# Row-sum division of a graph propagation layer: from the adjacency's free axis to per-partition scales, with reordered queues

## The edit

The adjacency is divided by the row sum of the node on the partitions (`row_inv` along m) instead of that of the node along the free axis. With r the row sums and D = diag(1/r), the hops of the kernel before multiply by D adj. Since (D adj)^j h = D (adj D)^j (r h), h is now first multiplied by r (`h_scale`, one product with the layer norm's rstd), the hops multiply by adj D, and the last hop's result is scaled by 1/r per partition (`row_inv`) as `w0h` is added to it; the k0 term takes that r back out (`h0_scale` = k0 / r). The four transposes and the VectorE product of each group go; a GpSimd product (`scaled_adjacency`), the small `scale_h` and `h0_scale`, and pieces by graph in `multiple(k, 0)` and `hop(k, 3)` come. The queues of TensorE, ScalarE, VectorE and GpSimd are written in another order throughout; the diff shows of them the part around the third layer of groups 2 and 3.

```diff
--- before.py
+++ after.py
-        row_sum, row_inv = (sb(n, [P, GROUPS, G]) for n in ("row_sum", "row_inv"))
+        row_sum, row_inv, h_scale, h0_scale = (sb(n, [P, GROUPS, G]) for n in (
+            "row_sum", "row_inv", "h_scale", "h0_scale"))
...
-        def normal_at(k):
-            return factor_points[:, :, k].rearrange("p f s n -> p f (s n)")
-
-        def in_halves(ap):
-            return ap.rearrange("p (f s) n -> p f (s n)", f=2)
+        def by_pair(ap):
+            return ap.rearrange("p (f s) n -> p f s n", f=2)
...
-            def spread_inverse(k):
-                until(pe, "tz", k)
-                pe.wait_ge(sem["row_inv"], 2 * (k + 1))
-                for g in range(G):
-                    last = pe.transpose(bank_b(k)[:, g, :], row_inv[:, k, g:g + 1].to_broadcast([P, P]), ident[:])
-                last.then_inc(sem["inv_ps"], 1)
-
             def y1_t(k):
-                until(pe, "at_n", k)
                 until(pe, "y1", k)
...
             def hop(k, n):
                 until(pe, ("ht", "t2", "t1")[n - 1], k)
+                if n == 1:
+                    until(pe, "at_n", k)
                 if n == 2:
...
-            gate_x(3, R_GATE); gate_nmp(3, R_GATE); gate_conv(3, R_GATE); gate_x(3, Z_GATE); gate_nmp(3, Z_GATE)
-            gate_conv(3, Z_GATE); gate_nmp(3, N_GATE); gate_conv(3, N_GATE); spread_inverse(3); hop(2, 1)
-            gather3(0); gather3(1); y1_t(3); hop(2, 2); prop_in(3); hop(2, 3); hop(3, 1); hidden3(0, 1)
-            hidden3(0, 0); hop(3, 2); down3(0, 0); hop(3, 3); down3(0, 1); hidden3(1, 0); gather3(2); hidden3(1, 1)
-            down3(1, 0); down3(1, 1); hidden3(2, 1); hidden3(2, 0); last_gather3(3, 0); last_gather3(3, 1)
-            down3(2, 0); down3(2, 1); last_hidden3(3, 0, 0); last_hidden3(3, 0, 1); last_hidden3(3, 1, 0)
-            last_down3(3, 0); last_hidden3(3, 1, 1); last_down3(3, 1); keep_clock_late(0, 0); keep_clock_late(0, 1)
...
+            gate_x(3, R_GATE); gate_nmp(3, R_GATE); prop_in(2); gate_x(3, Z_GATE); y1_t(2); gate_conv(3, R_GATE)
+            gate_nmp(3, Z_GATE); gate_conv(3, Z_GATE); gate_nmp(3, N_GATE); gate_conv(3, N_GATE); gather3(0)
+            gather3(1); hop(2, 1); y1_t(3); hop(2, 2); prop_in(3); hop(2, 3); hop(3, 1); hidden3(0, 1); hidden3(0, 0)
+            hop(3, 2); hidden3(1, 0); hop(3, 3); hidden3(1, 1); down3(0, 0); down3(0, 1); gather3(2); down3(1, 0)
+            down3(1, 1); hidden3(2, 0); hidden3(2, 1); last_gather3(3, 0); last_gather3(3, 1); down3(2, 0)
+            down3(2, 1); last_hidden3(3, 0, 0); last_hidden3(3, 0, 1); last_hidden3(3, 1, 0); last_hidden3(3, 1, 1)
+            last_down3(3, 0); last_down3(3, 1); keep_clock_late(1, 0); keep_clock_late(1, 1); keep_clock_late(1, 2)
+            keep_clock_late(0, 0); keep_clock_late(0, 1); keep_clock_late(0, 2)
...
-                    nc.scalar.activation(to, tile("ht", k), ACT.Identity, bias=column("prop_b"),
-                                         scale=column("prop_k", 0)).then_inc(sem["w0h"], 1)
+                    act.wait_ge(sem["row_inv"], 3 * (k + 1))
+                    for g in range(G):
+                        last = nc.scalar.activation(to[:, g, :], tile("ht", k)[:, g, :], ACT.Identity,
+                                                    bias=column("prop_b"), scale=h0_scale[:, k, g:g + 1])
+                    last.then_inc(sem["w0h"], 1)
...
-            nmp_high(3); hidden_n(3); conv_high(3); gate_r(3); apply2(0); apply2(1); gate_z(3); three_z(3)
-            gate_n(3); multiple(2, 1); multiple(2, 2); apply1(2); multiple(2, 0); agg3(0); agg3(1); multiple(3, 2)
-            apply1(3); multiple(3, 1); hidden3(0, 0); hidden3(0, 1); multiple(3, 0); apply2(2); hidden3(1, 0)
-            agg3(2); hidden3(1, 1); apply2(3); hidden3(2, 0); hidden3(2, 1); last_agg3(3, 0); last_agg3(3, 1)
...
+            apply2(0); gate_z(3); apply2(1); three_z(3); gate_n(3); multiple(2, 2); apply1(2); agg3(0); multiple(2, 1)
+            agg3(1); multiple(2, 0); multiple(3, 2); apply1(3); multiple(3, 1); multiple(3, 0); hidden3(0, 1)
+            hidden3(0, 0); apply2(2); hidden3(1, 0); hidden3(1, 1); agg3(2); apply2(3); hidden3(2, 0); hidden3(2, 1)
...
-            def normal_adjacency(k):
-                until(dve, "inv_ps", k)
-                dve.wait_ge(at_in[k], 16 * loads_of[k])
-                V.tensor_tensor(normal_at(k), in_halves(bank_b(k)), in_halves(tile("at", k)), ALU.mult
-                                ).then_inc(sem["at_n"], 1)
+            def scale_h(k):
+                until(dve, "r1", k)
+                dve.wait_ge(sem["row_inv"], 3 * (k + 1))
+                V.tensor_tensor(h_scale[:, k], rstd[1][:, k], row_sum[:, k], ALU.mult).then_inc(sem["h_scale"], 1)
 
             def scaled_h(k):
                 until(dve, "in_ps", k)
-                until(dve, "r1", k)
-                V.tensor_tensor(tile("ht", k), bank_a(k), rstd[1][:, k].unsqueeze(2).to_broadcast([P, G, P]), ALU.mult
+                until(dve, "h_scale", k)
+                V.tensor_tensor(tile("ht", k), bank_a(k), h_scale[:, k].unsqueeze(2).to_broadcast([P, G, P]), ALU.mult
...
                 if n == 1:
                     V.scalar_tensor_tensor(out=to, in0=psum, scalar=column("prop_k", 3), in1=tile("w2h", k),
                                            op0=ALU.mult, op1=ALU.add).then_inc(sem["t2"], 1)
+                elif n == 2:
+                    V.tensor_tensor(to, psum, tile("w1h", k), ALU.add).then_inc(sem["t1"], 1)
                 else:
-                    V.tensor_tensor(to, psum, tile(("w1h", "w0h")[n - 2], k), ALU.add
-                                    ).then_inc(sem[("t1", "prop")[n - 2]], 1)
+                    for g in range(G):
+                        last = V.scalar_tensor_tensor(out=to[:, g, :], in0=psum[:, g, :],
+                                                      scalar=row_inv[:, k, g:g + 1], in1=tile("w0h", k)[:, g, :],
+                                                      op0=ALU.mult, op1=ALU.add)
+                    last.then_inc(sem["prop"], 1)
...
             def row_inverse(k):
                 until(dve, "row_sum", k)
                 V.tensor_scalar(row_sum[:, k], row_sum[:, k], ROW_SUM_EPS, None, ALU.add).then_inc(sem["row_inv"], 1)
-                dve.wait_ge(sem["row_inv"], 2 * k + 1)
+                dve.wait_ge(sem["row_inv"], 3 * k + 1)
                 V.reciprocal(row_inv[:, k], row_sum[:, k]).then_inc(sem["row_inv"], 1)
+                dve.wait_ge(sem["row_inv"], 3 * k + 2)
+                V.tensor_scalar(h0_scale[:, k], row_inv[:, k], column("prop_k", 0), None, ALU.mult
+                                ).then_inc(sem["row_inv"], 1)
...
-            minus_mean(2, 1); scaled_h(2); apply2(0); apply2(1); gate_v(3); normal_adjacency(3); twice_n(3)
-            twice_y1(3); hop(2, 1); stats1(3); moments(3, 1); hop(2, 2); agg3(0); scaled_h(3); hop(2, 3)
-            minus_mean(3, 1); leaky_relu(2); hop(3, 1); stats2(2); moments(2, 2); hop(3, 2); agg3(1)
-            minus_mean(2, 2); apply2(2); hop(3, 3); leaky_relu(3); residual3(0); stats3(0); stats2(3); moments(3, 2)
...
+            minus_mean(1, 2); apply2(0); minus_mean(2, 1); apply2(1); gate_v(3); scale_h(2); scaled_h(2); twice_n(3)
+            twice_y1(3); hop(2, 1); stats1(3); moments(3, 1); hop(2, 2); agg3(0); scale_h(3); scaled_h(3)
+            minus_mean(3, 1); hop(2, 3); hop(3, 1); leaky_relu(2); agg3(1); hop(3, 2); stats2(2); moments(2, 2)
+            hop(3, 3); minus_mean(2, 2); leaky_relu(3); apply2(2); residual3(0); stats2(3); moments(3, 2); agg3(2)
...
+            def scaled_adjacency(k):
+                until(pool, "left", k)
+                until(pool, "right_own", k)
+                pool.wait_ge(sem["row_inv"], 3 * (k + 1))
+                pool.wait_ge(at_in[k], 16 * loads_of[k])
+                Q.tensor_tensor(factor_points[:, :, k], by_pair(tile("at", k)), by_pair(
+                    row_inv[:, k].unsqueeze(2).to_broadcast([P, G, P])), ALU.mult).then_inc(sem["at_n"], 1)
...
-            twice_x(0); edge_weights(2); add_odd(2); twice_x(1); norm(0, 1); norm(1, 1); edge_weights(3); twice_x(2)
-            residual2(0); residual2(1); add_odd(3); norm(0, 2); norm(1, 2); add_eps3(0); add_eps3(1); norm(2, 1)
-            twice_x(3); norm(3, 1); add_eps3(2); residual2(2); norm(2, 2); residual2(3); add_eps3(3); norm(3, 2)
...
+            norm(3, 0); edge_weights(0); add_odd(1); edge_weights(1); scaled_adjacency(0); twice_x(0); shifted_x1(2)
+            edge_weights(2); norm(0, 1); add_odd(2); scaled_adjacency(1); twice_x(1); norm(1, 1); edge_weights(3)
+            shifted_x1(3); add_eps3(0); residual2(0); norm(0, 2); twice_x(2); add_odd(3); residual2(1)
+            scaled_adjacency(2); scaled_adjacency(3); norm(1, 2); norm(2, 1); add_eps3(1); twice_x(3); norm(3, 1)
+            residual2(2); add_eps3(2); norm(2, 2); residual2(3); add_eps3(3); norm(3, 2); norm(0, 3); norm(1, 3)
```

(88 more changed lines are left out.)

30 lines of the change are left out of this document (7 added, 23 removed).

## The program it belongs to

```python
h_trans = jnp.einsum('bni,oi->bno', h, W)
row_sum = adj.sum(axis=2, keepdims=True) + EPS
adj_norm = adj / row_sum
curr = h_trans
out = conv_w[0] * curr
for k in range(1, 4):
    curr = jnp.einsum('bnm,bmo->bno', adj_norm, curr)
    out = out + conv_w[k] * curr
out = out + conv_b[0]
out = jnp.where(out >= 0, out, 0.2 * out)
# around it: x = layernorm(x + out)
```

## The kernel as it stood

| what | value |
|---|---|
| time, median of 3 runs | 173.28 us (172.9 to 173.3) |
| span of the profiled execution | 169.3 us (its cores 168.6 to 169.3 us) |
| TensorE products busy | 163.7 us, 97% of the span |
| TensorE weight loads busy | 151.2 us, 89% |
| VectorE busy | 125.9 us, 74% |
| ScalarE busy | 101.5 us, 60% |
| GpSimd busy | 69.0 us, 41% |
| granted TensorE clock | 0.998 to 1.000 on all cores |
| chain that ended last | TensorE 83%, DMA 5%, VectorE 4%, ScalarE 3% |

### Its profile

One profiled execution on the slowest core, in us unless ns is written; L12 is line 12 of the kernel. 1 busy time (PEld: TensorE's weight loads), 2 busy tenths in 40 slices (PEclk: granted clock), 3 DMA queues, 4 the chain that ended last, 5 costly groups with the idle time before them and its releaser, 6 DMA issues.

```text
span 169.3 us, 3425 instructions; the slowest of 8 cores (168.6 to 169.3 us)
## 1 busy us (share of the span) xinstructions
PE 163.7 (97%) x1214; PEld 151.2 (89%) x1214; DVE 125.9 (74%) x372; ACT 101.5 (60%) x212; POOL 69.0 (41%) x71
## 2 busy tenths in 40 slices
PE   7898999999999999999999999999999998999992
PEld 7898888989999999999889999998999887898992
DVE  0267999998988976116397488573998889899892
ACT  3145759999884754573846640499213586945762
POOL 1265069991420620742003191212589234348231
DMA  6799922100000000000000000000000000000113
GB/s 152 189 290 329 278 95 66 54 12 0 0 4 0 0 4 2 0 4 0 0 0 0 4 2 0 4 0 2 2 4 0 0 0 0 4 0 0 60 70 124
DMA packets 5057, 7.42 MB, mean 44 GB/s; under 512 B 688, under 2 KB 2736, under 8 KB 5040
## 3 DMA queue, kind: packets, MB, share of 16 engines
q1 hardware_dynamic: 4320, 6.72, 13.2%
q10 hardware_dynamic: 720, 0.48, 1.0%
HBM read 6.15 MB, written 1.05 MB: 43 GB/s over the span
## 4 chain that ended last, share of the span: by engine, by line
PE 83%; DMA 5%; DVE 4%; ACT 3%; SPq 2%; issue 1%; POOL 1%; ACTq 0%; DVEq 0%
PE banks L225 17%; PE banks L226 16%; PE banks L227 16%; PE banks L231 12%; PE banks L338 9%; DMA work<-in_x 5%; PE banks L541 3%; PE banks L383 2%; PE banks L366 1%; PE banks L348 1%; PE banks L322 1%; ACT work L760 1%; SPq L252 1%; PE banks L315 1%; PE banks L475 1%; PE banks L482 1%
## 5 line engine op out<-in xcount | busy, mean ns | idle before, releaser
L1310 POOL TENSOR_TENSOR rstd<-ve,minus_half 128x4 f32<-128x4 f32 x15 | 16.0, 1069 | 26.4 <-DVE ve L922 26.0
L236 ACT ACTIVATE halves<-banks 128x512 fp32r<-128x512 f32 (+1 forms) x17 | 9.5, 572 | 12.6 <-PE banks L231 11.0
L338 PEld LDWEIGHTS banks<-w,work 128*128 128x128 f32 x128 | 15.2, 192 | 0.7 <-issue 0.2
L338 PE MATMUL banks<-w,work 128*128 128x128 f32 x128 | 15.7, 276 | 0.0
L225 PE MATMUL banks<-halves,wt_hi 128*128 128x512 f32 x36 | 14.7, 410 | 0.0
L227 PE MATMUL banks<-halves,wt_lo 128*128 128x512 f32 x36 | 14.1, 391 | 0.0
L226 PE MATMUL banks<-halves,wt_hi 128*128 128x512 f32 x36 | 14.0, 390 | 0.0
L1342 POOL TENSOR_TENSOR work<-work 128x512 f32<-128x512 f32 x4 | 5.1, 1283 | 21.3 <-ACT work L708 21.3
L231 PEld LDWEIGHTS banks<-work,factor_points 128*128 128x128 f32 x96 | 11.9, 191 | 1.8 <-DVE work L1079 0.9
L231 PE MATMUL banks<-work,factor_points 128*128 128x128 f32 x96 | 12.9, 279 | 0.5 <-ACT work L760 0.4
L1348 POOL TENSOR_TENSOR work<-work 128x512 f32<-128x512 f32 x4 | 5.1, 1282 | 17.6 <-ACT work L743 17.6
(11 more groups left out here) (215 smaller groups left out, 517.9 us busy)
## 6 DMA issues: line engine op xcount, KB each, us to landing
work<-in_at SPq DMA_DIRECT2D x4, 256.0 KB, 7.0
ad<-in_ad SPq DMA_DIRECT2D x4, 256.0 KB, 6.6
work<-in_x SPq DMA_DIRECT2D x3, 256.0 KB, 7.7
out<-work SPq DMA_DIRECT2D x3, 256.0 KB, 2.2
factor_points<-in_even_taps SPq DMA_DIRECT2D x1, 576.0 KB, 8.5
work<-in_odd_taps SPq DMA_DIRECT2D x1, 512.0 KB, 9.5
work<-in_products_ih SPq DMA_DIRECT2D x1, 384.0 KB, 9.1
w<-in_w SPq DMA_DIRECT2D x1, 256.0 KB, 8.8
```

The costliest lines, as they stand in the source:

```text
L236: return nc.scalar.activation(to, from_, ACT.Copy)
L338: last = pe.matmul(bank_b(k)[:, g, :], tile(("hn0", "hn1", "hn2", "hn3")[c], k)[:, g, :], w2[:, c, :], start=(c == 0 and g == 0), stop=(c ...
L1310: return Q.tensor_tensor(to, base, minus_half[:], ALU.pow)
```

## Timing with the edit

Slower: a run takes 3.5% more time than it did.

The kernel after takes 179.21 us (median of four executions, 179.08 to 179.35) against 173.19 us for the kernel before on the same chip: a ratio of 1.0351, 95% interval 1.0336 to 1.0366. It is slower by 3.5%, 6.0 us, where 171.8 us was forecast. In some executions the cores of one die were granted a lower clock and the time was some per cent longer; times and ratios here are of the others alone.

A forecast was written before the change was run, and what follows sets the result against it. TensorE was taken to bound the kernel: 173.3 us less 1.76 us for the removed transposes plus 0.3 us given back made 171.8 us, with a range of 170.6 to 173.2 us.

The forecast's parts named there:

- TensorE sets the time: Whole kernel: TensorE, busy 97% of the span and 83% of the wait chain, turns removed work into time almost one for one.
- The transposes' worth as TensorE's work: Sixteen transposes spreading the inverse row sums leave TensorE's queue: 0.88 + 0.44 + 0.44 = 1.76 us gained.
- The 0.44 us of it: Last group's four transposes, off the chain: gained because group 2's second hop is released some 0.6 us sooner.
- The new order's cost: Rewritten queues: only small queueing effects, counted with the last group's third hop in the 0.3 us given back.
- the 0.3 us that it gave back: Allowance added to the time for the last group's third hop and small queueing effects of the new order.
- Most of it is hidden, since no engine is near full: Work added on GpSimd, VectorE and ScalarE runs beside TensorE and mostly costs no time; 0.3 us given back.
- The transposes' worth in time: Removing the sixteen transposes shortens the kernel's time by 1.76 us, before 0.3 us is given back.
- the third hop as 0.67 us more: Last group's third hop on VectorE: four pieces, 1.36 us, replace one 0.69 us addition, with little to hide the extra.
- a new link that was called tiny: VectorE's new small scaling `scale_h`, one of two scalings called tiny and given no size of their own.
- The strongest way to the other side: Two GpSimd products, 2.57 us, ahead of groups 1 and 2's norms stall TensorE: 174.1 us; chance of slower overall 0.11.

The follow-up runs named there:

- the padding: Kernel after with GpSimd's element-wise steps cut to one graph of four, each also doing an unread 128x4 power: 172.44 us, ratio 1.0083.

## Looking back

### Why the prediction was wrong

It forecast 171.8 us from three steps: TensorE sets the time; the sixteen transposes taken from it are worth 1.76 us; what is added elsewhere is hidden but for 0.3 us. The kernel took 179.2 us against 173.2 us. The main cause is the new order of the queues, under which operations of VectorE are held until operations of GpSimd are over, and TensorE waits for them.

1. **The transposes' worth as TensorE's work: right.** Counted at undisturbed intervals, TensorE's own work fell from 154.7 to 153.0 us, by 1.7 us. The 0.44 us of it that was to come onto the path by an earlier release of the second hop of group 2 was not measured apart.

2. **The new order's cost: the step that failed.** The prediction took the rewritten queues for small effects within the 0.3 us that it gave back. They are the main cause: the old arithmetic in the new order took 4.2% more than the kernel before (1.0399 to 1.0443), the whole change 3.5%, and the new arithmetic in the old order only 0.75%. By the spans of the slowest core, 169.1 us before, these are 7.3, 8.3 and 1.4 us.

3. **How the order costs it: VectorE's operations held up by GpSimd's.** An operation of VectorE that reads two inputs from SBUF (the cores' on-chip memory), or scales one that lies in SBUF, and starts while a product or sum of GpSimd on 128x256 or 128x512 numbers runs, was held until that was over: a small step of group 2's second layer norm (`minus_mean(2, 1)`), 4 numbers per partition with a median of 152 ns, took 1.23 us, from 0.06 us after GpSimd's `add_eps3(1)` began until 0.02 us after its end; the normalisation `apply2(1)` then met GpSimd's `twice_x(3)`, and TensorE stood 1.95 us. On core 0 VectorE's operations were so lengthened by 9.8 us in 15 cases, against 2.8 us in 6 before, and TensorE's waits rose from 10.4 to 18.5 us; the old arithmetic in the new order had 9.4 us in 14 cases. With three quarters of GpSimd's element-wise work left out, the kernel after came to 0.9989 of the kernel before and the kernel before, so cut, to 0.9976: the loss was gone. With each cut step lengthened again by a power of 128x4 numbers, which kept GpSimd busy for 79 us instead of 72 us but held VectorE up for only 0.5 us, the ratio was 1.0083. Of the 3.6 points between 0.9989 and 1.0351, the length of GpSimd's steps explains 0.9 and the hold-ups 2.7, some 4.6 us of 173; by the spans of the slowest core it is 1.6 and 6.8 us. Either way the hold-ups are the larger part. The Trainium skill has this as an exclusive lock, on the page "SBUF — State Buffer", section "Who interferes with whom": VectorE and GpSimd share a pair of SBUF ports, and whichever issues first has it for the whole instruction, while the other fully blocks. The trace agrees with it for GpSimd's operations of 128x256 and 128x512: the held operations end 0.12 to 0.25 us short of GpSimd's end plus their own usual time. It works the other way round too: GpSimd's products of the adjacency, 1.03 us at the shortest, took 1.49 us where VectorE's product had begun 0.14 us earlier. For GpSimd's powers it does not hold as stated, as the last part shows.

4. **"Most of it is hidden, since no engine is near full": the wrong reading.** Busy shares of 74% for VectorE and 41% for GpSimd said nothing about two engines that exclude each other at some operations, and an average over the span hides that from 140 to 160 us VectorE was busy for 91% of the time before and 94% after, time in which it was held included. The kernel before had the signs: its fifteen `minus_mean` operations ran from 143 to 939 ns, with a median of 155 ns. I read means of groups, not their maxima.

5. **The transposes' worth in time: wrong too, apart from the order.** In the old order the new arithmetic was 0.75% slower, not 0.85% faster. It stood 1.3 us ahead of the kernel before at 141 us and had lost that by 145 us, where TensorE waits for VectorE's chain of the last two groups (1.22 us for `scaled_h(3)`): `scale_h(3)`, a new operation of 0.15 us, took 0.92 us beside GpSimd's `add_eps3(2)`, and the third hop in four pieces took 1.12 us instead of 0.69 us. With `add_eps3(2)` one place later the ratio fell from 1.0075 to 1.0033, 0.7 us. So the new arithmetic in the old order came at best within 0.3% of the kernel before. By the sizes above the rest of the 1.7 us went to what it adds to that chain; no run has the third hop whole again, so this part is worked out and not shown. The prediction had the third hop as 0.67 us more, at the right place; it was 0.43 us, twice on the path, and with it a new link that was called tiny.

6. **The strongest way to the other side** was named as GpSimd's two products ahead of the norms of groups 1 and 2, at 174.1 us. Those products did run there, for 2.5 us, but with them moved away the median span of the cores fell by only some 1.3 us (on another chip), and VectorE was held up for 10.8 us instead of 9.8 us. The engine was right; a queue's lateness was the smaller part, 0.9 of 3.6 points in the cut and lengthened kernel.

What stays open: in which part of the span the order loses. The old order up to 90 us with the new one behind it took 1.0287 of the kernel before, the reverse 1.0359, and together the two losses are more than the whole; each has a seam of 1.7 to 1.9 us, so that they can't be added. Open too is what the whole change costs exactly, 3.5% by the times or 4.7% by the spans, and with it whether the new arithmetic gains or loses in the new order. The counts of waits and hold-ups are of one execution each.

### What to carry to other kernels

Before reordering queues or giving work to GpSimd, look at min, median and max of VectorE's smallest operations: here one that took 0.15 us in the median and 0.9 to 1.2 us at the most was being held, and each new order changes which operations meet. An operation taken off the busiest engine is worth its time only up to the next stretch in which another engine's chain sets the pace; here 1.3 us were in hand at 141 us and gone at 145 us. Change arithmetic and order in separate steps: here the one was worth less than 1% either way, the other +2.8 to +4.2%.

### What the runs showed of the hardware

- A VectorE operation can be stretched from 0.15 us to 1.23 us by a GpSimd operation of 128x512 elements. Next to GpSimd's powers of 128x4 numbers, which last 1.01 us at the shortest, none was: of the kinds of VectorE's operations that are held elsewhere, 32 overlapped with powers alone in the kernel before, 24 in the kernel after and 44 with the padding, and none took over 0.03 us more. So GpSimd's length alone doesn't hold VectorE. This differs from the Trainium skill's "SBUF — State Buffer", section "Who interferes with whom", by which the first to issue has the ports for its whole instruction; for the powers the measurement decides. That a power reads and writes few numbers would explain it, but no run here varied that.
- GpSimd is held by VectorE as well: powers took 1.39 us instead of 1.01 us where a VectorE product on two SBUF inputs had begun 0.17 us earlier, and a GpSimd product of 128x512 took 1.74 us instead of 1.25 us.
- VectorE's operations that read PSUM (`hop`, `scaled_h`, `gate_v`, `nmp_low`) ran at their usual length beside long GpSimd operations, and so did its statistics of the layer norm, which read one input from SBUF. That fits the same section of the Trainium skill, by which VectorE with at most one SBUF input and outside its two-port modes does not contend with GpSimd.
- GpSimd's products and sums are not proportional to their size: 128x512 took 1.25 to 1.30 us when nothing held them (1.03 to 1.05 us where one input is spread over a row), 128x256 0.75 us and 128x128 0.45 to 0.46 us.
